# A two-layer transformer stack: positions of matched width, one shared angle table, key rows on a second queue

**Trace summary.** How to read it: one execution, slowest core, us unless ns; L and a number is a source line. 1 busy time by engine, 2 the same in 40 slices (tenths; PEclk the granted TensorE clock), 3 DMA queues, 4 the chain that set the end, 5 groups by cost and what they waited for, 6 DMA issues and landing times. The chain is left out here.

```text
span 1161.9 us, 21715 instructions
## 1 busy us (share of the span) xinstructions
PE 975.2 (84%) x8805; PEld 360.6 (31%) x8805; DVE 744.8 (64%) x893; ACT 691.4 (60%) x1331; POOL 348.1 (30%) x542
## 2 busy tenths in 40 slices
PE   2249558967898899889999988999999899999784
PEld 1113123412234223242223334334332332333342
DVE  9136437646665768957888857885899668762111
ACT  2014215637465578565888845775788658779551
POOL 5845762397352401224001132312111100110411
PEclk9567678867798979899999988998999889999888
DMA  4240221000040400002000100400000000000000
GB/s 107 50 55 17 40 32 25 2 1 1 1 56 2 55 1 2 2 1 29 2 2 2 27 4 2 56 2 10 1 2 2 2 10 2 1 3 2 1 10 10
DMA packets 22027, 18.25 MB, mean 16 GB/s; under 512 B 2664, under 2 KB 21800, under 8 KB 21928
## 3 DMA queue, kind: packets, MB, share of 16 engines
q1 hardware_dynamic: 21112, 16.79, 9.3%
q10 hardware_dynamic: 816, 0.08, 0.1%
HBM read 2.76 MB, written 1.05 MB: 3 GB/s over the span
## 5 line engine op out<-in xcount | busy, mean ns | idle before, releaser
L907 ACT ACTIVATE probs<-ps 128x512 f32<-128x512 f32 (+2 forms) x1152 | 587.1, 573 | 273.9 <-PE ps L570 261.6
L778 DVE TENSOR_REDUCE max_parts<-ps 128x2 f32<-128x1024 f32 (+1 forms) x512 | 582.2, 1183 | 129.0 <-PE ps L551 65.6
L596 PE MATMUL ps<-probs,v_cols 128*32 128x256 f32 (+1 forms) x4864 | 375.4, 387 | 49.6 <-POOL probs L1074 42.9
L547 PE MATMUL ps<-k_rows,q_rows 48*128 48x512 bf16 (+3 forms) x832 | 170.3, 380 | 42.0 <-DMA q_rows<-qs_terms 30.4
L1074 POOL TENSOR_SCALAR_AFFINE_SELECT probs<-probs 128x512 f32<-128x512 f32 x128 | 81.3, 640 | 395.6 <-ACT probs L907 395.3
L570 PE MATMUL ps<-q_rows,k_rows 50*128 50x512 bf16 (+3 forms) x832 | 169.4, 374 | 26.8 <-issue 10.2
L596 PEld LDWEIGHTS ps<-probs,v_cols 128*32 128x32 f32 x4864 | 102.2, 111 | 218.6 <-issue 148.5
L771 DVE TENSOR_REDUCE max_parts<-ps 128x4 f32<-128x512 f32 x64 | 61.1, 955 | 100.2 <-PE ps L551 99.8
L570 PE MATMUL ps<-q_rows,k_rows_early 50*128 50x512 bf16 (+1 forms) x448 | 95.3, 369 | 7.8 <-ACT probs L907 6.0
L570 PEld LDWEIGHTS ps<-q_rows,k_rows 50*128 50x128 bf16 x832 | 44.4, 94 | 178.4 <-ACT probs L907 121.6
L547 PE MATMUL ps<-k_rows_early,q_rows 48*128 48x512 bf16 (+2 forms) x448 | 89.7, 367 | 5.2 <-DVE max_parts L778 2.9
(11 more groups left out here) (150 smaller groups left out, 715.2 us busy)
## 6 DMA issues: line engine op xcount, KB each, us to landing
q_rows<-qs_terms SPq DMA_DIRECT2D x96, 64.0 KB
k_rows<-ks_terms SPq DMA_DIRECT2D x72, 64.0 KB
k_rows_early<-ks_terms SPq DMA_DIRECT2D x24, 64.0 KB
x_res<-in_L_attn_x SPq DMA_DIRECT2D x4, 256.0 KB, 6.0
q_rows<-neg_max_rows SPq DMA_DIRECT2D x64, 4.0 KB
out_x<-x_res SPq DMA_DIRECT2D x4, 256.0 KB, 2.3
w_t<-in_L_ffn_w SPq DMA_DIRECT2D x2, 256.0 KB, 6.6
w_qkv_raw<-in_L_attn_w_qkv SPq DMA_DIRECT2D x1, 192.0 KB, 4.2
```

Of the source, the lines that this page charges most:

```text
L547: last = pe.matmul(PS[:, bank + e, at:at + w], Q[rows, b, 2 * g + pair, P * q:P * (q + 1)], k[rows, 2 * g + pair, 0:w], start=True, stop=( ...
L596: last = pe.matmul(PS[32 * j:32 * (j + 1), O_BANK, q0 + lo:q0 + hi], VX[:, l, kt, v:v + 32], PR[:, s, at + lo:at + hi], start=(kt == 0 and ...
L778: dve.tensor_reduce(MX[:, c, q, 2 * pair:2 * pair + 2], PS[:, 2 * (use % 2):2 * (use % 2) + 2, 0:w], AX.X, ALU.max).then_inc(m_read, 1)
L907: act.activation(PR[:, slot + i, 0:w_all], PS[:, E_BANK0 + use % E_BANKS, 0:w_all], ACT.Exp, scale=SCALE)\
```

**Timings so far.**

| | before |
|---|---|
| median of 3 runs | 1165.52 us (1156.34 to 1171.76) |
| profiled execution | 1163.72 us, span 1161.9 us |
| PE busy | 975.2 us (84%) |
| DVE busy | 744.8 us (64%) |
| ACT busy | 691.4 us (60%) |
| POOL busy | 348.1 us (30%) |
| mean granted TensorE clock of the span | 0.882 |

**Reference program.**

```python
def _rotate(x, cos, sin):
    x1 = x[..., 0::2]
    x2 = x[..., 1::2]
    rx1 = x1 * cos - x2 * sin
    rx2 = x1 * sin + x2 * cos
    return jnp.stack([rx1, rx2], axis=-1).reshape(x.shape)

x = x + L0_attn(layernorm(x), w_qkv, w_o, log_scale)   # angle = pos * freq * exp(log_scale of the head)
x = x + L0_ffn(layernorm(x), w1, b1, w2, b2)           # weights alpha * sign(w), exact gelu
x = x + L1_attn(layernorm(x), W_q, W_k, W_v, W_o)      # angle = pos * freq, the same for all heads
x = x + L1_ffn(layernorm(x), w_gate, w_up, w_down)     # int weights / 127, silu(gate) * up
```

**Modification.** The plan changes in these ways. LEAD goes from 5 to 6, the transpose of a unit's maxima comes two positions after its last maxima step and not one, and the gate has two buffers and not one. Among the maxima steps left in a unit, a position takes the one whose width is nearest to that of its exponential step. Side jobs of TensorE go to positions of their own (at most one such job, or group of jobs, in a position), and the feed-forward's second product is done in two halves. `EARLY` is empty, so all side jobs come at the end of a position, on every engine.

For layer 1, GpSimd computes one table of angles (32 rows for each block of positions) in three parts over three positions and its cosines once, in place of four full blocks; TensorE spreads the table to the 128 rows of each block by eight matmuls with a 0/1 matrix, and ScalarE copies the results.

Key rows of the first two blocks are issued on ScalarE's queue; query and later key rows stay on SyncE's, with a block's three terms at later positions. The rows of ones and the weights are loaded by other places in the order: ones before the first rows, weights after the rows of block 0. The split of those two blocks' keys is shared by VectorE and ScalarE; the first normalisation and all query splits are on GpSimd. The sign of the layer-0 weights is taken on ScalarE, and GpSimd's part of their preparation is spread over positions 20, 22 and 23. The masks are built after the first normalisations, and VectorE's chain of tiny row-number operations waits less often.

```diff
-LEAD = 5
+LEAD = 6
 LAG = 2
+TURN = 2
 PRSTEPS = 3
-GATES = 1
+GATES = 2
...
+BY_ACT = {("ks", 0, 0), ("ks", 0, 1)}
...
-    -1: [("stats", 0, 0), ("angle", 0, 0), ("norm", 0, 0, 0), ("sin", 0, 0), ("xt", 0, 0, 0), ("angle", 0, 1),
-         ("cos", 0, 0), ("q", 0, 0), ("k", 0, 0), ("qs", 0, 0), ("ks", 0, 0), ("v", 0, 0), ("kload", 0, 0),
-         ("qload", 0, 0), ("sin", 0, 1), ("cos", 0, 1), ("stats", 0, 1), ("norm", 0, 1, 0), ("angle", 0, 2),
-         ("angle", 0, 3)],
-    0: [("xt", 0, 1, 0)],
-    1: [("q", 0, 1), ("qs", 0, 1), ("qload", 0, 1)],
-    3: [("k", 0, 1), ("ks", 0, 1), ("kload", 0, 1)],
-    4: [("v", 0, 1), ("sin", 0, 2), ("sin", 0, 3)],
-    5: [("cos", 0, 2), ("cos", 0, 3)],
-    9: [("stats", 0, 2), ("norm", 0, 2, 0)],
+    -1: [("stats", 0, 0, 0), ("angle", 0, 0), ("angle", 0, 2, 0), ("norm", 0, 0, 0), ("sin", 0, 0), ("xt", 0, 0, 0),
+         ("cos", 0, 0), ("stats", 0, 1, 0), ("angle", 0, 1), ("sin", 0, 1), ("q", 0, 0), ("k", 0, 0), ("qs", 0, 0),
+         ("ks", 0, 0), ("kload", 0, 0, 0, 1, 2), ("v", 0, 0), ("qload", 0, 0, 0, 1, 2), ("norm", 0, 1, 0), ("xt", 0, 1, 0), ("masks",),
+         ("cos", 0, 1), ("table",), ("stats", 0, 2, 0), ("stats", 0, 3, 0), ("angle", 0, 2, 1)],
+    0: [("q", 0, 1), ("angle", 0, 2, 2), ("qs", 0, 1)],
+    1: [("k", 0, 1), ("ks", 0, 1), ("kload", 0, 1, 0, 1, 2), ("wload",), ("angle", 0, 3, 0)],
+    2: [("v", 0, 1), ("angle", 0, 3, 1)],
+    3: [("angle", 0, 3, 2)],
+    4: [("sin", 0, 2), ("sin", 0, 3), ("angle", 1, 0, 0)],
+    5: [("angle", 1, 0, 1)],
+    6: [("angle", 1, 0, 2)],
+    7: [("sin", 1, 0)],
+    8: [("cos", 0, 2), ("norm", 0, 2, 0)],
+    11: [("cos", 0, 3)],
...
+    17: [("v", 0, 2)],
+    18: [("cos", 1, 0)],
+    19: [("turn", 0)],
+    20: [("sign",), ("bin", 0)],
+    22: [("bin", 1)],
...
+EARLY = set()
...
+    def move_rows(p, kind, l, b):
+        for at, term in ((p + 1, 0), (p + 2, 1), (p + 2, 2)):
+            side[at].append((kind, l, b, term))
...
+    heavy = {p for p, jobs in FIXED.items() if any(job[0] in ("q", "k", "v", "xt", "turn") for job in jobs)}
+
+    def put(p, *jobs):
+
+        while p in heavy:
+            p += 1
+        heavy.add(p)
+        if any(job[0] in M_REST for job in jobs):
+            m_rest.add(p)
+        side[p] += jobs
+        return p
...
+        width = BLK
         if ei < last and p not in rest:
             n, t = STEPS[ei]
             if n in m_end and p >= m_end[n] + LEAD:
                 e_at[p] = STEPS[ei]
-                pv_at[p + LAG] = STEPS[ei]
...
+                width = BLK - exp_step(n, t)[1]
+        if todo_m and p not in m_rest:
+
+            n, left = todo_m[0]
+            t = min(left, key=lambda t: (abs(max_step(n, t)[2] - width), t))
+            left.remove(t)
+            m_at[p] = (n, t)
+            if not left:
+                todo_m.pop(0)
+                m_end[n] = p
+                side[p].append(("msplit", n))
+                side[p + TURN].append(("maxt", n))
...
+                    q = put(p + LAG + 2, ("at", l, b))
+                    q = put(q + 1, ("proj", l, b))
+                    side[q + 1].append(("stats", l, b, 1))
+                    waiting.append((q + 1, "ffn", l, b))
+                    if (l, b) == (0, 3) and late_k:
+                        move_rows(p, "kload", 1, 2)
+        if p >= FIRST_SPREAD and spreads and p not in heavy:
+            put(p, ("spread", spreads.pop(0)))
...
+            side[p].append(("norm", l, b, int(what == "ffn")))
+            q = put(p + 3, ("xt", l, b, int(what == "ffn")))
             if what == "ffn":
...
+                q += 1
+                chunks = list(range(CHUNKS[l]))
+                for group in (chunks[:CHUNKS[l] // 2], chunks[CHUNKS[l] // 2:]):
+                    q = put(q, *[("up", l, b, c) for c in group])
+                    rest.add(q)
+                for half in range(2):
+                    q = put(q + 2 - half, ("down", l, b, half))
...
+        def load_rows(eng, kind, dst, which, term_of, done, parts=(0, 1, 2)):
+
+            no = TERM_NO[kind][(kind,) + which]
+            for term in parts:
+                eng.wait_ge(terms[kind], 3 * no + term + 1)
+                for n in range(PARTS):
+                    if term_of[n] == term:
+                        for e in range(2):
+                            at = HALF * e + DH * n
+                            eng.dma_start(dst[at:at + DH, :, :], SPL[kind][HALF * e:HALF * (e + 1), term, :])\
+                              .then_inc(done, 16)
+
 
...
+            def spread(job):
+
+                b = job[1]
+                pe.wait_ge(freq_ready, 3)
+                pe.wait_ge(sin_ready[1, 0], 2)
+                pe.wait_ge(cos_ready[1, 0], 1)
+                rows = slice(32 * b, 32 * (b + 1))
+                for n in range(2):
+                    pe.matmul(PS[:, e_bank(E_USE[job] + n), :], SEL[rows, :], TAB[rows, n, :], start=True, stop=True)\
+                      .then_inc(e_full, 1)
 
             def turn_weights(job):
```

More of the change, by code:

```diff
@@ new lines @@
+    16: [("k", 0, 2), ("ks", 0, 2)],
+    17: [("v", 0, 2)],
[3 more added lines that the diff above has]
+    22: [("bin", 1)],
+    23: [("deq",)],
+    24: [("norm", 0, 3, 0)],
+    25: [("turn", 1)],
+    27: [("turn", 2)],
+    28: [("xt", 0, 3, 0)],
+    30: [("q", 0, 3), ("qs", 0, 3)],
+    32: [("k", 0, 3), ("ks", 0, 3)],
+    33: [("v", 0, 3)],
+    36: [("turn", 3)],
+    38: [("turn", 4)],
+    40: [("turn", 5)],
+}
+FIRST_SPREAD, FIRST_FFN = 42, 34
@@ L106 @@
+E_REST = set()
+M_REST = set()
+EARLY = set()
+E_JOBS = {"xt": 1, "v": 1, "at": 1, "maxt": 1, "turn": 1, "spread": 2, "up": 1}
 M_JOBS = {"q": 1, "k": 1, "out": 1, "proj": 1, "down": 1}
+CHUNKS = (C0, C1)
 def plan():
     side = defaultdict(list)
+    def move_rows(p, kind, l, b):
+        for at, term in ((p + 1, 0), (p + 2, 1), (p + 2, 2)):
+            side[at].append((kind, l, b, term))
     for p, jobs in FIXED.items():
         side[p] += jobs
+        for job in jobs:
+            if job[0] in ("q", "k") and p >= 0 and (job[0] + "s",) + job[1:] not in BY_ACT:
+                move_rows(p, job[0] + "load", *job[1:])
@@ L113, in plan @@
     m_at, e_at, pv_at, rest = {}, {}, {}, set(E_REST)
+    m_rest = {p for p, jobs in FIXED.items() if p >= 0 and any(job[0] in M_REST for job in jobs)}
     m_end, e_end = {}, {}
-    free = 26
+    heavy = {p for p, jobs in FIXED.items() if any(job[0] in ("q", "k", "v", "xt", "turn") for job in jobs)}
[7 more added lines that the diff above has]
+        return p
@@ L116, in plan @@
     late_k = False
     waiting = []
-    p = mi = ei = 0
+    spreads = [0, 1, 2, 3]
+    free = 0
+    p = ei = 0
     last = len(STEPS)
+    todo_m = [(n, [t for k, t in STEPS if k == n]) for n in range(len(UNITS))]
     while ei < last or waiting or p < max(side):
[L121 to L128, removed]
+        width = BLK
@@ L168, in plan @@
                 if b != 2 or (0, 3) in e_end:
-                    side[p + 6].append(("kload", l, b))
+                    move_rows(q, "kload", l, b)
                 else:
                     late_k = True
-                side[p + 7].append(("v", l, b))
-                free = p + 8
+                q = put(q + 1, ("v", l, b))
+            free = q + 1
         p += 1
     return side, m_at, e_at, pv_at, range(-1, max(max(side), max(pv_at)) + 1)
+UNIT_END = {n: TPB * (b + 1) - 1 for n, (l, b, g) in enumerate(UNITS)}
@@ L178, with side_jobs @@
 SIDE, M_AT, E_AT, PV_AT, POSITIONS = plan()
-JOBS = [job for p in POSITIONS for job in SIDE[p]]
-UNIT_END = {n: TPB * (b + 1) - 1 for n, (l, b, g) in enumerate(UNITS)}
+def side_jobs(p, early):
+    return [job for job in SIDE[p] if (job[0] in EARLY and p >= 0) == early]
+JOBS = [job for p in POSITIONS for early in (True, False) for job in side_jobs(p, early)]
 STEP_NO = {step: i for i, step in enumerate(STEPS)}
+M_ORDER = [M_AT[p] for p in sorted(M_AT)]
+M_FIRST = {step for i, step in enumerate(M_ORDER) if i == 0 or M_ORDER[i - 1][0] != step[0]}
@@ L184, in number @@
+M_LAST = {step for i, step in enumerate(M_ORDER) if i == len(M_ORDER) - 1 or M_ORDER[i + 1][0] != step[0]}
 def number(*kinds):
@@ L191 @@
 TERM_NO = {"qs": number("qs"), "ks": number("ks")}
-STATS_NO = {job: i for i, job in enumerate(j for j in JOBS if j[0] in ("stats", "proj") or j[:2] == ("down", 0))}
-LAST_NO = {job: i for i, job in enumerate(j for j in DOWN_NO if j[1] == 1)}
+STATS_NO = number("stats")
+LAST_NO = {job: i for i, job in enumerate(j for j in DOWN_NO if j[1] == 1 and j[3] == 1)}
 DIAG_NO = {s: i for i, s in enumerate(s for s in STEPS if s[1] >= TPB * UNITS[s[0]][1])}
@@ L200, in ring_uses @@
     for p in POSITIONS:
[L201 to L220, removed]
+        for turn in range(2):
+            if p in E_AT and (turn == 0 or not exp_merged(*E_AT[p])):
+                e_use[E_AT[p] + (turn,)] = e
+                e += 2
+            if p in M_AT and (turn == 0 or not max_merged(*M_AT[p])):
```

(149 more changed lines are left out.)

574 lines of the change are left out of this document (273 added, 301 removed).

**Forecast.** The prediction took TensorE to set the pace from 600 us on, with the gain in the first 300 us: 1165 - 12 - 15 - 45 + 6 = 1099 us, taken as 1097, range 1050 to 1135 us.

**Effect.** Run time went down by 6.6%.

The changed kernel takes 1085.82 us (median, 1084.67 to 1093.27) against 1164.02 us of the kernel before on the same chip, 78 us less. The ratio of the means is 0.9342 (0.9266 to 0.9418). The profiled executions have spans of 1085.0 and 1161.9 us.

What follows compares the result with a forecast made beforehand.

Steps and rivals of the forecast that it cites:

- its four terms: Whole kernel: start 12 us less, block 1's rows 15 less, GpSimd 45 less, spreading matmuls 6 more.
- pairing wide steps with wide ones: Maxima and exponential steps: pairing leaves TensorE's work as it is, so little gain was expected; no size given.
- to set the pace from 600 us on: From 600 us: TensorE sets the pace, busy 96.09 of the 100 us from 800 on, at clock 0.97.
- all the gain in the first 300 us: First 300 us: the time to be won was said to lie here, where the change acts most.
- 12 us less at the start: Start: keys on ScalarE's queue and ones earlier let both transfers run side by side, about 12 us less.
- 15 us less from the second block's rows: Block 1's rows: on two queues they no longer hold back the first maxima's rows on SyncE, an estimated 15 us.
- one table and shorter pieces win 45 us: GpSimd, stretches from 120 and 240 us: one table and shorter pieces win 45 of 63 us, waits and clock together.
- the spreading of the table at 6 us: TensorE, layer 1's angles: eight spreading matmuls at 0.71 us each cost 6 us.
- The way to a slower end: Feed-forward to layer 1's rows: one side job per position stretches the chain, exponentials stall and end alone; 1200 us.

**Why the forecast time was right, and which of its steps were not.**

The forecast of 1097 us, 68 us less, met 1085.82 us, 78 us less, but the sum behind it did not come out: of its four terms two were several times too large, one was too small, and the largest rested in part on a table that won nothing that shows. That the total came close is in part luck, as two parts that the sum does not have made up for it. The main cause of the measured gain is not one part: GpSimd stands in the way less (its weight preparation and its normalisations), and wide steps are paired with wide ones. Putting each back alone in the changed kernel cost 18 us (weight preparation as one block, 1103.7 us), 20 us by the medians and 14 by the spans (the former normalising instruction, 1105.6 us) and 25 us (maxima steps in order, 1111.2 us).

- The forecast had no term for pairing wide steps with wide ones, as TensorE, busy for 96 of 100 us, was taken to set the pace from 600 us on. This step failed: with the steps in order the kernel took 25 us more. By the ends of the units only some 5 us of that loss lie behind 600 us, where the forecast expected little, and 18 us before, where it did not look for it. A busy share did not tell which engine sets the pace. In the timeline of the changed kernel four exponentials of 512 columns take 2.26 us (5.08 us for nine), two maxima of 1024 columns 2.30 us (5.75 us for five), and TensorE comes round every 2.22 us: three engines tie. A narrow step beside a wide one then saves nothing, 2.73 us for a position with 256 columns of maxima beside 512 of exponentials, while matched narrow positions took 2.44, 2.09 and 1.66 us. Why the unmatched one takes longer than a full one is not shown.
- The forecast placed all the gain in the first 300 us. By the ends of the units 44 of 76 us were won there and 32 us behind it.
- The forecast expected two issue queues to let the transfers run side by side, 12 us less at the start and 15 us less from the second block's rows. Both terms were mis-sized. The first maxima start at 48.08 us and not 50.65, and with the keys back on SyncE's queue at 48.94. That kernel took 1092.7 us, 7 us more by the medians and 2 by the spans, with ranges that overlap. The last key row was issued by 36.25 us on the second queue and the data came at 48.08, so the transfers set the start, not the issue. The Trainium skill (DMA: Bandwidth & Descriptors, section on queues, rings and completion order) says that SyncE and ScalarE each own a queue row with rings on the same 16 DMA engines, "not a DMA engine or descriptor generator of their own". The two starts, 48.08 and 48.94 us, agree.
- The forecast said that GpSimd's angles, splits and weight preparation delay the masks, and that one table and shorter pieces win 45 us. The direction held: the waits for masks fell from 42.9 to 14.7 us, and with the weight preparation in one block a wait of 8.1 us and a lower clock (0.77 for 0.87 over 80 us) came back. Between the ends of units 1 and 7, about the stretch that the 45 us were read from, the changed kernel wins 35 us, all its parts together. But the table won nothing that shows: with four full blocks of angles in its place, and layer 1's first rows later, the kernel took 1076.8 us, 9 us less. The forecast priced the spreading of the table at 6 us of TensorE's time, as eight times one instruction; the profile counts sixteen for the eight matmuls, and they took 9.0 us, and ScalarE waited 7.1 us for it and copied for 4.8, against GpSimd time that hardly anyone waited for.
- What the sum did not have at all is the normalising instruction. The change also writes it as multiply and add in place of subtract and multiply, 459 ns for 799, 64 times. TensorE waits for its result, and masks queue up behind it: with the former instruction the waits for both rose by 16.3 us.
- The way to a slower end (the exponential pass stalled behind layer 1's rows) did not come: in the plan the last exponential step is at position 350 with the change and 349 before, and from the end of unit 23, the ninth-last, on the changed kernel wins another 15 us.

Some of it stays open. With weight preparation, step order and the maxima's transpose put back together the kernel took 1126.3 us, 40 us short of the kernel before; the former places of the side jobs on top changed nothing (1125.3 us). The normalising instruction was put back alone only, so that its 14 to 20 us add to these 40 is likely and not shown. That leaves some 20 to 26 us. The second queue for keys may hold 2 to 7 of them, and the 9 us lost with the table come on top. No run here tells the rest apart: other GpSimd instructions in a new form, the former angle blocks together with slower masks, the feed-forward's halves, the second gate buffer, LEAD, the order of the jobs in a position.

**What to carry to other kernels.**

When three engines come round in nearly the same time, look at what stands side by side in a position, and pair wide work with wide and narrow with narrow: here that was worth 25 us, though TensorE was busy for 96 of 100 us. Work on a helper engine costs what others wait for, so ask of each piece who waits behind it. A shorter instruction on a path of masks and normalisations was worth 14 to 20 us, while a table that saved 35 us of GpSimd's time won nothing that shows. A wait that goes can come back at another place: with the transpose of the maxima one position earlier TensorE waited 13 us more for the split and 17 us less before the exponentials. Ask of a second issue queue whether the issue or the transfer ends the wait: here the data came 12 us after the last issue, and the queue moved the start by 0.9 us.

**What the runs showed of the hardware.**

GpSimd's time for one source depends on the form of the instruction. On 128 x 512 values, subtracting a constant as the only operation took 1495 ns in the kernel before, multiplying by a constant and adding another 621 ns. On 128 x 128 values with two values per partition, subtract and multiply took 809 ns (with the former instruction put back in the changed kernel), multiply and add 459 ns. The groups of GpSimd in the kernel before:

```profile
L409 POOL TENSOR_SCALAR cos_sin<-cos_sin 128x512 f32<-128x512 f32 x6 | 9.0, 1495 | 0.5
...
L408 POOL TENSOR_SCALAR cos_sin<-cos_sin 128x512 f32<-128x512 f32 x6 | 3.7, 621 | 0.5
```

The normalising instruction of the kernel before on VectorE, with its shortest, median and longest time:

```profile
L395 DVE TENSOR_SCALAR x_norm<-x_res,ln_mv,ln_tmp x4: 340/342/353, 10.5 to 11.3; 128x128 f32<-128x128 f32 x4
```

And on GpSimd after:

```profile
L446 POOL TENSOR_SCALAR x_norm<-x_res,ln_tmp 128x128 f32<-128x128 f32 x64 | 28.5, 459 | 1.8
```

The Trainium skill (GPSIMD Engine Reference, section on engine selection) puts GpSimd at about half of VectorE's speed for operations on two tensors and at roughly line rate for one. For two sources of 128 x 512 values the kernel before agrees in the sum of the turned queries (1269 ns on GpSimd, 679 ns on VectorE) and not in the subtraction behind it (1157 and 977 ns). For one source the runs agree only in the faster forms: VectorE normalised the same tile in 342 ns in the kernel before, so 459 ns is near it and 809 ns is not. The measurement decides.
